# Local attention: weight transposes one round ahead of the contexts, norms one group later, and an FP4 input moved in front of the last gather

## Chip, cores and metric

One Trainium2 chip, one core. The metric is the device time of one launch in microseconds, median over several executions. TensorE does matmuls and transposes, ScalarE copies and activation functions, VectorE selection and elementwise work, GpSimd a few elementwise products; they run side by side and meet at semaphores.

## The reference, cut to what matters

Two layers over 2048 tokens of width 128. Layer 0 (a state space block and a mixture of experts) is untouched. Layer 1 is a local attention followed by an FP4 feed-forward:

```
h = layernorm(x)*(1+ca) + sa
q, v = relu(h @ encoder_query), relu(h @ encoder_value)    # 8 heads of 16
for each head:
    dist    = sqrt(sum(metric * (q[t-0..t-63] - q[t])**2) + 1e-8)
    keep the 32 nearest of the 64; infl = exp(-dist), normalised
    context = sum(infl * v) + gate * 0.1 * (q/|q|) @ (U @ V)
    out     = q * context
x = x + ga * (out @ decoder)
h = layernorm(x)*(1+cb) + sb
x = x + gb * fp4_linear(silu(fp4_linear(h, w_gate)) * fp4_linear(h, w_up), w_down)
```

`fp4_linear` quantises both operands in blocks of 16.

## The kernel before

Tokens lie in 16 tiles of 128, four to a chunk (`NCH` = 4). The local attention goes over `NBT` = 8 batches of 256 queries; a batch has four groups (`g`), a group two blocks of 32 queries for all 8 heads, which are four tiles of 128 rows and 96 columns.

TensorE (`window_tensor`): `distances(b)` makes the four groups' squared distances (L1816 to L1833, near_made) in two PSUM banks in turn. The loop over `b` waits for the normalised weights of batch b; for each group it transposes four weight tiles (L1869, weights_turned), waits for ScalarE's copy (w_T_ready) and makes the contexts (L1876, contexts_made); then it decodes a chunk after every second batch (L1843) and makes the distances of batch b+2. The norms of the queries (L1849) stand between distances 0 and 1.

ScalarE (`window_scalar`): `copy_near` copies each group's distances twice (L1718, L1720), `closeness` takes root and exponential of the batch (L1727, L1728), `scale_queries` prepares the queries of the batch after (L1748), and L1759 copies the transposed weights to SBUF in two buffers. After batch 0 stand a logarithm and an exponential over the norms (L1733, L1734).

VectorE (`window_vector`): per group, `fold` (L1566) and four rounds of MAX8 (L1584) and MATCH_REPLACE8 (L1588) find the 32 nearest; then 16 weightings (L1608), a reciprocal of the sums (L1614, sums_ready), and `window_out(b)`: the gather of the batch before (`gather`, L1671), and then by turns, for even b, the product with q for a chunk (L1627) and the FP4 input of an earlier chunk (`fp4_input`: layernorm rows L224 to L232 and ten steps of `quantise`, L1906 to L1915), for odd b the addition of a decoded chunk (L1636, L1638) with its layernorm statistics (L210 to L217). Two more calls of `window_out` follow the last batch. In batch 0, after group 0, the norms are read from PSUM (L1596, L1597).

GpSimd (`window_pool`): multiplies the weights by the reciprocals (L1657, weights_ready), and takes the layernorm's rstd of a chunk (L263). Before the first batch it makes two products for the Hebbian term (L1651, L1653).

The feed-forward (`fp4_tensor`, `fp4_scalar`, `fp4_vector`) transposes the quantised weights, makes gate and up tile by tile (L2036, copied by L1979 and L1980), multiplies and quantises them on VectorE (L1940, L1906 to L1915), and adds the result (L1950, L1952).

Of the kernel before, what the change touches and what calls it, by code (L numbers as in the profile page):

```python
# [21 lines left out]
P = 128  # L22
# [3 lines left out]
NCH = 4  # L26
# [32 lines left out]
WK = 96  # L59
# [50 lines left out]
def adaln_layers_kernel(nc, x_dram, pack_dram, out_dram):  # L110
    cols, widths = weight_columns()
    ctx = ExitStack()
    with ctx:
# [5 lines left out]
        def sem(name):  # L119
            if name not in sems:  # L120
                sems[name] = ctx.enter_context(nc.semaphore(name))
            return sems[name]
# [3 lines left out]
        def bank(n, width=512, at=0):  # L126
            return ps[:, n * 512 + at:n * 512 + at + width]
# [3 lines left out]
        def w(name, lo=0, hi=None, rows=P):  # L131
            n, at, width = cols[name]
            return packs[n][0:rows, at + lo:at + (width if hi is None else hi)]
# [19 lines left out]
        ident = w("ident")  # L153
# [1334 lines left out]
        v_win = D.take([NB, C])  # L1488
# [11 lines left out]
        weight = (scratch3[:, 0:16 * WK].rearrange("p (a b) -> p a b", a=16), weight_odd)  # L1500
        w_T = scratch3[:, 1536:1536 + 1024].rearrange("p (a b) -> p a b", a=2)
# [12 lines left out]
        NBT = NGR // 4  # L1514
# [4 lines left out]
        def window_vector(v, chain):  # L1519
# [37 lines left out]
            for b in range(NBT):  # L1557
                nb = near[:, b % 2, :, :]
                exact = EXACT if b == 0 else 0

                def fold(g):

                    v.wait_ge(sem("near_copied"), 4 * b + g + 1)
                    if 4 * g >= exact:
                        older, newer = (nb[:, 4 * g:4 * g + 4, k:k + BQ] for k in (0, FOLD))
                        v.tensor_tensor(newer, newer, older, ALU.max).then_inc(sem("folded"), 1)  # L1566
                        counts["folded"] += 1

                def values(i, rnd):

                    if i < exact:
                        return nb[:, i, :] if rnd == 0 else left_all[:, i, :]
                    return nb[:, i, BQ:WK] if rnd == 0 else left[:, i, :]

                fold(0)
                for g in range(4):
                    v.wait_ge(sem("folded"), counts["folded"])
                    removed = [0] * 4
                    for n in range(17):
                        rnd, i = n // 4, 4 * g + n % 4  # L1580
                        if n < 16:
                            if rnd > 0:
                                v.wait_ge(sem("taken"), removed[n % 4])
                            v.max(top8[:, i, :], values(i, rnd)).then_inc(sem("top8_ready"), 1)  # L1584
                        rnd, i = (n - 1) // 4, 4 * g + (n - 1) % 4
                        if n > 0 and (rnd < 3 or i < exact):
                            v.wait_ge(sem("top8_ready"), 64 * b + 16 * g + n)
                            v.match_replace(values(i, 1), top8[:, i, :], values(i, rnd), GONE).then_inc(sem("taken"), 1)  # L1588
                            counts["taken"] += 1
                            removed[i % 4] = counts["taken"]  # L1590
                        if n == 12 and g < 3:
                            fold(g + 1)
                    if b == 0 and g == 0:
                        v.wait_ge(sem("q_norm_ready"), NCH)
                        norms = ps[:, NORM_BANK * 512:NORM_BANK * 512 + T]
                        v.tensor_scalar(ctx_T[:, :], norms, 0.01, None, ALU.max).then_inc(sem("q_norm_held"), 1)  # L1596
                        v.tensor_scalar(heb_T[:, :], norms, 0.04, 0.1, ALU.is_gt, ALU.mult)\  # L1597
                            .then_inc(sem("q_norm_held"), 1)
                v.wait_ge(sem("taken"), counts["taken"])
                v.wait_ge(sem("top8_ready"), 64 * (b + 1))  # L1600
                v.wait_ge(sem("closeness_ready"), b + 1)
                for i in range(16):
                    o = weight[b % 2][:, i, :]
                    if i < exact:
                        v.scalar_tensor_tensor(o, left_all[:, i, :], 0.5 * GONE, o, ALU.is_lt, ALU.mult,
                                               accum_out=w_sum[:, i:i + 1]).then_inc(sem("tile_summed"), 1)
                    else:
                        v.scalar_tensor_tensor(o, nb[:, i, :], top8[:, i, 7:8], o, ALU.is_ge, ALU.mult,  # L1608
                                               accum_out=w_sum[:, i:i + 1]).then_inc(sem("tile_summed"), 1)
                v.wait_ge(sem("tile_summed"), 16 * (b + 1))  # L1610
                chain(v.tensor_scalar(w_sum[:, :], w_sum[:, :], 1e-8, None, ALU.add))
                if b > 0:
                    v.wait_ge(sem("weights_ready"), b)
                v.reciprocal(w_inv[:, :], w_sum[:, :]).then_inc(sem("sums_ready"), 1)  # L1614
                window_out(v, chain, b)
            for b in range(NBT, NBT + 2):
                window_out(v, chain, b)

        def window_out(v, chain, b):


            c = (b - 4) // 2
            if 1 <= b <= NBT:
                gather(v, chain, b - 1)
            if b % 2 == 0 and 0 <= c + 1 < NCH:
                part = ctx_T[:, (c + 1) * CH:(c + 2) * CH]
                v.tensor_tensor(part, part, q_T[:, PAD + (c + 1) * CH:PAD + (c + 2) * CH], ALU.mult)\  # L1627
                    .then_inc(sem("sparse_ready"), 1)
            if b % 2 == 0 and 0 <= c < NCH:
                fp4_input(v, chain, c)  # L1630
            c = (b - 3) // 2
            if b % 2 == 1 and 0 <= c < NCH:
                v.wait_ge(sem("decoded"), c + 1)
                rows = slice(4 * c, 4 * c + 4)
                d3 = h[:, rows, :]
                chain(v.tensor_tensor(d3, bank(6 + c % 2).rearrange("p (t c) -> p t c", c=C),  # L1636
                                      mod[:, 1, 2, :].unsqueeze(1).to_broadcast([P, 4, C]), ALU.mult))
                chain(v.tensor_tensor(x[:, rows, :], x[:, rows, :], d3, ALU.add))  # L1638
                layernorm_stats(v, c)
# [124 lines left out]
        def window_tensor(pe):  # L1764
# [73 lines left out]
            def decode(c):  # L1838
# [4 lines left out]
                    i = pe.matmul(bank(6 + c % 2, C, j * C), ctx_T[:, at:at + P], w("decoder"), start=True, stop=True)  # L1843
                i.then_inc(sem("decoded"), 1)

            distances(0)
            pe.wait_ge(sem("v_copied"), FIRST_VALUES)
            for c in range(NCH):
# [11 lines left out]
            for b in range(NBT):  # L1860
                pe.wait_ge(sem("weights_ready"), b + 1)
                if b >= 2:
                    pe.wait_ge(sem("contexts_used"), 2 * (b - 1))
                for g in range(4):
                    k = 4 * b + g
                    if k >= 2:
                        pe.wait_ge(sem("w_T_ready"), k - 1)
                    for i in range(4):
                        m = pe.transpose(bank(2 + k % 2, P, i * P)[0:WK, :], weight[b % 2][:, 4 * g + i, :], ident)  # L1869
                    m.then_inc(sem("weights_turned"), 1)  # L1870
                    pe.wait_ge(sem("w_T_ready"), k + 1)
                    for bl in range(2):
                        for p in range(4):
                            tile = 2 * bl + p // 2
                            at = tile * P + (p % 2) * 64
                            m = pe.matmul(bank(4 + b % 2, 64, (2 * g + bl) * 64)[32 * p:32 * p + 32, :],  # L1876
                                          v_win[0:WK, 2 * k + bl, 32 * p:32 * p + 32], w_T[0:WK, k % 2, at:at + 64],
                                          start=True, stop=True)
                    m.then_inc(sem("contexts_made"), 1)
                if b >= 2 and b % 2 == 0:  # L1880
                    decode(b // 2 - 1)
                if b + 2 < NBT:
                    distances(b + 2)
# [44 lines left out]
        def fp4_input(v, chain, c):  # L1928

            layernorm_rows(v, chain, c, h, 1, 3)  # L1930
            src, dst = (a[:, 4 * c:4 * c + 4, :].rearrange("p t c -> p (t c)") for a in (h, hn))
            quantise(v, chain, src, dst, w_tmp[:, 0:4 * C], w_scratch).then_inc(sem("rows_ready"), 4)
            v.wait_ge(sem("rows_ready"), NT * ROWS["e"] + 4 * (c + 1))
# [255 lines left out]
```

## Time and profile before

| | us |
|---|---|
| median of 3 executions | 1167.05 (1163.11 to 1179.84) |
| the profiled execution | 1172.01 |
| its span | 1170.2 |
| VectorE busy | 816.7 (70%) |
| TensorE busy | 826.7 (71%), mean granted clock 0.869 |
| ScalarE busy | 674.6 (58%) |
| GpSimd busy | 247.9 (21%) |

The local attention begins at about 803 us and its last gather ends at 1083.9; the feed-forward's first product on VectorE starts at 1104.72. Starts in a timeline are counted from the start of the span. The number in square brackets is the idle time of that engine just before the row, with what ended it.

### The profile page before, as it was taken

To read this page: it belongs to the slowest core of one execution; us is meant where nothing else is said; L and a number is where in the kernel's file an instruction comes from. 1 tells how busy PE (TensorE), PEld (TensorE's weight loads), DVE (VectorE), ACT (ScalarE), POOL (GpSimd) and SP (SyncE) were. 2 spreads that over 40 slices of the span, in tenths; PEclk is the share of its full clock that TensorE was granted. 3 is DMA by queue.
4 is the path that set the end of the run, shared out by engine and by line. 5 is a ranking of instruction groups with operands and counts; after the bars stand their busy time and mean duration, and the time that the engine had idled before them with its cause. 6 is when DMAs were issued, how large, how long until landed. Compare 5 with 4: busy or idle time off the path is not lost. (4 is left out here: it accounts for less than half of the span.)

```text
span 1170.2 us, 17172 instructions
## 1 busy us (share of the span) xinstructions
PE 826.7 (71%) x6027; PEld 408.1 (35%) x6027; DVE 816.7 (70%) x2741; ACT 674.6 (58%) x1075; POOL 247.9 (21%) x147
## 2 busy tenths in 40 slices
PE   2755667767765168889899989997775666664574
PEld 1212232323223012222222226555654454543354
DVE  6789999999998343432323324544898788997897
ACT  6584545555446357899999993323664444442331
POOL 3136967576640000000000000001030010101000
PEclk7876998989897579999999999998997777775787
DMA  5000000000002652010000000000000000000000
GB/s 208 0 1 0 1 1 0 1 0 1 0 1 55 100 114 43 1 29 1 1 1 1 2 1 1 1 1 1 2 2 1 3 1 2 2 2 1 1 10 27
DMA packets 14120, 18.11 MB, mean 15 GB/s; under 512 B 1118, under 2 KB 12830, under 8 KB 13774
## 3 DMA queue, kind: packets, MB, share of 16 engines
q1 hardware_dynamic: 14030, 16.97, 6.3%
q8 instruction: 49, 0.80, 0.3%
q14 instruction: 41, 0.34, 0.1%
HBM read 12.47 MB, written 4.49 MB: 14 GB/s over the span
## 5 line engine op out<-in xcount | busy, mean ns | idle before, releaser
L1150 ACT ACTIVATE arena<-ps 128x1024 f32<-128x1024 f32 (+3 forms) x320 | 261.2, 921 | 33.3 <-PE ps L1199 29.3
L811 POOL TENSOR_TENSOR arena<-arena 128x1024 f32<-128x1024 f32 x64 | 152.1, 2377 | 81.8 <-DVE arena L454 61.6
L1199 PE MATMUL ps<-arena 128*32 128x512 f32 (+3 forms) x1280 | 154.2, 554 | 16.1 <-DVE arena L1003 11.9
L454 DVE TENSOR_TENSOR_SCAN arena<-ps,arena 128x512 f32<-128x512 f32 x128 | 155.0, 1252 | 0.5 <-ACT ps L567 0.4
L745 PE MATMUL ps<-arena,pack 128*128 128x512 f32 x256 | 129.6, 630 | 2.7 <-DVE arena L461 2.7
L1178 PE MATMUL ps<-arena 51*128 51x512 bf16 (+3 forms) x640 | 101.9, 359 | 38.4 <-ACT arena L1150 21.1
L1003 DVE TENSOR_TENSOR arena<-arena 128x256 f32<-128x256 f32 x128 | 52.2, 424 | 93.3 <-ACT arena L1150 80.5
L567 ACT ACTIVATE ps<-arena 128x512 f32<-128x512 f32 x128 | 87.0, 689 | 42.0 <-DVE arena L454 41.7
L732 PE MATMUL ps<-arena 96*128 96x512 bf16 x128 | 42.2, 412 | 93.6 <-DVE arena L461 82.2
L553 ACT ACTIVATE arena<-ps 128x512 f32<-128x512 f32 x64 | 38.2, 597 | 79.6 <-PE ps L732 79.6
L1178 PEld LDWEIGHTS ps<-arena 51*128 51x128 bf16 x640 | 25.9, 94 | 161.3 <-ACT arena L1150 140.0
L461 DVE TENSOR_TENSOR arena<-arena,ps 128x1024 f32<-128x1024 f32 x64 | 78.2, 1222 | 3.6 <-PE ps L745 1.4
L270 POOL TENSOR_SCALAR ms<-ms 128x4 f32<-128x4 f32 x12 | 3.3, 278 | 362.3 <-DVE hn L306 342.7
L1584 DVE MAX8 top<-pack 128x8 f32<-128x64 f32 (+1 forms) x384 | 78.8, 219 | 0.0
L1876 PE MATMUL ps<-pack,arena 96*32 96x64 f32 x512 | 20.9, 314 | 75.5 <-ACT pack L1759 75.5
L745 PEld LDWEIGHTS ps<-arena,pack 128*128 128x128 f32 x256 | 52.0, 204 | 50.8 <-issue 38.8
L1718 ACT ACTIVATE arena<-ps 128x384 f32<-128x384 f32 x32 | 15.7, 490 | 76.8 <-PE ps L1833 76.8
L732 PEld LDWEIGHTS ps<-arena 96*128 96x128 bf16 x128 | 8.6, 99 | 143.2 <-DVE arena L461 126.4
L1415 ACT ACTIVATE arena<-ps 128x1024 f32<-128x1024 f32 (+1 forms) x24 | 22.5, 952 | 58.6 <-PE ps L1458 58.6
L1588 DVE MATCH_REPLACE8 pack<-top,pack 128x64 f32<-128x64 f32 (+1 forms) x260 | 55.2, 212 | 0.0
L1759 ACT ACTIVATE pack<-ps 96x512 f32<-96x512 f32 x32 | 18.8, 588 | 53.4 <-PE ps L1869 53.4
L1199 PEld LDWEIGHTS ps<-arena 128*32 128x32 f32 x1280 | 25.7, 109 | 60.8 <-DVE arena L1003 31.2
(300 smaller groups left out, 1590.7 us busy)
## 6 DMA issues: line engine op xcount, KB each, us to landing
arena<-k_parts_dram SPq DMA_DIRECT2D x48, 64.0 KB
arena<-q_parts_dram SPq DMA_DIRECT2D x48, 64.0 KB
pack<-in_pack_dram SPq DMA_DIRECT2D x1, 1600.0 KB, 9.8
q_parts_dram<-arena SPq DMA_DIRECT2D x4, 384.0 KB, 4.5
k_parts_dram<-arena SPq DMA_DIRECT2D x4, 384.0 KB, 10.3
pack<-in_pack_dram SPq DMA_DIRECT2D x1, 1238.5 KB, 12.3
out_dram<-x SPq DMA_DIRECT2D x4, 256.0 KB, 2.3
pack<-in_pack_dram SPq DMA_DIRECT2D x1, 833.5 KB, 4.8
```

The lines of the kernel that those rows point to most:

```text
L454: v.tensor_tensor_scan(states[:, it % 2, hf, :], bank(DECAY_BANK + hf), inflow[:, it % 2, hf * TC:(hf + 1) * TC], first, ALU.mult, ALU.add ...
L461: v.tensor_tensor(read[:, it % 2, :].rearrange("p (a t) -> p a t", a=2), states[:, it % 2, :, :], bank(C_BANK + it % 2).unsqueeze(1).to_br ...
L567: s.activation(bank(DECAY_BANK + hf), delta[:, hf, tok], ACT.Exp, scale=neg_a[:, NST * hf + n:NST * hf + n + 1]).then_inc(sem("decay_ready ...
L732: pe.matmul(dst, bc_sel[0:3 * 2 * NST, NST * which + n, :], bc_stack[0:3 * 2 * NST, c * TC:(c + 1) * TC], start=True, stop=True).then_inc( ...
L745: i = pe.matmul(bank(SUM_BANK + hf), ident, read[:, it % 2, hf * TC:(hf + 1) * TC], start=False, stop=n == NST - 1)
L811: g.tensor_tensor(inflow[:, it % 2, :].rearrange("p (a t) -> p a t", a=2), du[:, :, c * TC:(c + 1) * TC], b_wide[:, it % 2, :].unsqueeze(1 ...
L1003: v.tensor_tensor(own, own, keep[:, :].unsqueeze(1).to_broadcast([P, 2, P]), ALU.min)\
L1150: s.activation(probs[:, k % 4, :, q0:CH], b[:, :, q0:CH], ACT.Exp, scale=HD ** -0.5)\
L1178: i = pe.matmul(ps[:, at + j * CH + q0:at + (j + 1) * CH], k_stack[rows, slot, kt * P:(kt + 1) * P], q_stack[rows, qc % 2, slot, q0:CH], s ...
L1199: i = pe.matmul(ps[32 * hh:32 * hh + VW, ACC_BANK * 512 + q0:(ACC_BANK + 1) * 512], vp[:, kt, at:at + VW], probs[:, (2 * n + hh // 2) % 4, ...
L1584: v.max(top8[:, i, :], values(i, rnd)).then_inc(sem("top8_ready"), 1)
L1588: v.match_replace(values(i, 1), top8[:, i, :], values(i, rnd), GONE).then_inc(sem("taken"), 1)
```

## The change

In batch 0 the two operations on the norms stand after group 1 instead of group 0. On TensorE the loop body is split into `turn_weights(k)` and `contexts(k)`, and within a batch the transposes of round k+1 stand ahead of the contexts of round k. The FP4 input of chunk 2 stands in front of the last gather instead of behind the product that follows it.

```diff
-                    if b == 0 and g == 0:
+                    if b == 0 and g == 1:
                         v.wait_ge(sem("q_norm_ready"), NCH)
...
             c = (b - 4) // 2
+            if b == NBT:
+                fp4_input(v, chain, c)
             if 1 <= b <= NBT:
                 gather(v, chain, b - 1)
...
-            if b % 2 == 0 and 0 <= c < NCH:
+            if b % 2 == 0 and 0 <= c < NCH and b < NBT:
                 fp4_input(v, chain, c)
...
+            def turn_weights(k):
+
+                if k >= 2:
+                    pe.wait_ge(sem("w_T_ready"), k - 1)
+                for i in range(4):
+                    m = pe.transpose(bank(2 + k % 2, P, i * P)[0:WK, :], weight[k // 4 % 2][:, 4 * (k % 4) + i, :], ident)
+                m.then_inc(sem("weights_turned"), 1)
+
+            def contexts(k):
+
+                b, g = k // 4, k % 4
+                pe.wait_ge(sem("w_T_ready"), k + 1)
+                for bl in range(2):
+                    for p in range(4):
+                        at = (2 * bl + p // 2) * P + (p % 2) * 64
+                        m = pe.matmul(bank(4 + b % 2, 64, (2 * g + bl) * 64)[32 * p:32 * p + 32, :],
+                                      v_win[0:WK, 2 * k + bl, 32 * p:32 * p + 32], w_T[0:WK, k % 2, at:at + 64],
+                                      start=True, stop=True)
+                m.then_inc(sem("contexts_made"), 1)
...
-                for g in range(4):
-                    k = 4 * b + g
-                    if k >= 2:
-                        pe.wait_ge(sem("w_T_ready"), k - 1)
...
+                turn_weights(4 * b)
+                for k in range(4 * b, 4 * b + 4):
+                    if k + 1 < 4 * b + 4:
+                        turn_weights(k + 1)
+                    contexts(k)
```

## Rows read from the trace of the kernel before

**Rows 1.** VectorE's waits, 820 to 1110 us: total, times, longest.

```profile
DVE hn L1671 <- PE ps L1876: 17.1, 6, 7.5
DVE arena L1566 <- ACT arena L1718: 8.4, 3, 3.8
DVE hn L1596 <- PE ps L1849: 4.3, 1, 4.3
DVE h L224 <- POOL rstd L263: 1.1, 1, 1.1
DVE h L1636 <- PE ps L1843: 1.0, 1, 1.0
```

**Rows 2.** Timelines of VectorE and ScalarE, norms: start, length, what, idle before.

```profile
835.91 2.29 DVE L1596 TENSOR_SCALAR hn<-ps 128x2048 f32<-128x2048 f32 x1 [4.27 <-PE ps L1849]
...
840.43 1.91 ACT L1733 ACTIVATE hn<-hn 128x2048 f32<-128x2048 f32 x1 [0.27 <-DVE h L1597]
```

**Rows 3.** Timelines of TensorE and ScalarE, weights and contexts of batch 1.

```profile
895.62 0.64 PE L1869 MATMUL ps<-pack,arena 128*96 128x128 f32 x4
906.03 0.66 PE L1876 MATMUL ps<-pack,arena 96*32 96x64 f32 x16 [9.77 <-ACT pack L1759]
906.62 1.09 PE L1869 MATMUL ps<-pack,arena 128*96 128x128 f32 x4
...
913.69 0.50 PE L1816 MATMUL ps<-bandb,identb 128*128 128x384 bf16 x1
...
905.41 0.57 ACT L1759 ACTIVATE pack<-ps 96x512 f32<-96x512 f32 x1
907.75 0.59 ACT L1759 ACTIVATE pack<-ps 96x512 f32<-96x512 f32 x1 [1.77 <-PE ps L1869]
```

**Rows 4.** Stretches (start:end, length, busy of each engine, PEclk, DMA): chain, two groups of distances.

```profile
905.40:913.70 8.30, 5.62 (x77) 3.60 (x78) 6.03 (x50) 2.35 (x5) 2.03 (x1) 0.50 0.01 3
913.70:918.30 4.60, 4.60 (x62) 3.80 (x59) 1.66 (x3) 0.00 (x0) 0.73 (x1) 0.54 0.00 0
918.30:920.90 2.60, 2.60 (x62) 2.23 (x59) 1.94 (x17) 0.87 (x2) 0.00 (x0) 1.00 0.00 0
```

**Rows 5.** Timeline of VectorE, end of batch 2.

```profile
911.34 0.25 DVE L1614 RECIPROCAL w_inv<-w_sum 128x16 f32<-128x16 f32 x1
913.83 1.00 DVE L1671 SCALAR_TENSOR_TENSOR hn<-ps,pack,hn 128x256 f32<-128x256 f32 x2 [2.23 <-PE ps L1876]
914.87 0.69 DVE L1627 TENSOR_TENSOR hn<-hn,arena 128x512 f32<-128x512 f32 x1
918.92 0.29 DVE L1566 TENSOR_TENSOR arena<-arena 128x128 f32<-128x128 f32 x1 [3.37 <-ACT arena L1718]
```

**Rows 6.** Timeline of VectorE, end of batch 3.

```profile
946.25 0.69 DVE L1636 TENSOR_TENSOR h<-ps,mod 128x512 f32<-128x512 f32 x1 [1.04 <-PE ps L1843]
...
950.43 0.29 DVE L1566 TENSOR_TENSOR arena<-arena 128x128 f32<-128x128 f32 x1 [1.24 <-ACT arena L1718]
```

**Rows 7.** Timelines of GpSimd and VectorE, end of batch 6.

```profile
1036.24 2.75 POOL L1657 TENSOR_TENSOR pack<-pack,w_inv 128x1536 f32<-128x1536 f32 x1 [21.88 <-DVE w_inv L1614]
...
1038.31 1.23 DVE L1627 TENSOR_TENSOR hn<-hn,arena 128x512 f32<-128x512 f32 x1
```

**Rows 8.** Timelines of TensorE, VectorE and ScalarE, last contexts to first feed-forward product.

```profile
1073.36 1.09 PE L1869 MATMUL ps<-pack,arena 128*96 128x128 f32 x4 [7.23 <-POOL arena L1657]
...
1084.71 2.07 PE L1843 MATMUL ps<-pack,hn 128*128 128x128 f32 x8 [1.85 <-DVE hn L1627]
...
1082.92 1.00 DVE L1671 SCALAR_TENSOR_TENSOR hn<-ps,pack,hn 128x256 f32<-128x256 f32 x2 [7.54 <-PE ps L1876]
...
1096.67 1.12 DVE L224 TENSOR_SCALAR h<-x,mv,rstd 128x128 f32<-128x128 f32 x4 [1.12 <-POOL rstd L263]
...
1104.72 1.62 DVE L1940 TENSOR_TENSOR arena<-arena 128x1408 f32<-128x1408 f32 x1
...
1096.17 0.46 ACT L1980 ACTIVATE arena<-ps 128x352 f32<-128x352 f32 x1
```

More of the change, by code:

```diff
@@ L1863, in window_tensor @@
                     pe.wait_ge(sem("contexts_used"), 2 * (b - 1))
-                for g in range(4):
-                    k = 4 * b + g
-                    if k >= 2:
-                        pe.wait_ge(sem("w_T_ready"), k - 1)
[L1868 to L1879, printed above, removed]
+                turn_weights(4 * b)
[3 more added lines that the diff above has]
+                    contexts(k)
                 if b >= 2 and b % 2 == 0:
```

## Prediction

> **What bounds the kernel now.** I read the busy line first, then VectorE's list of waits, then the timelines of each engine from 820 us on, because the edits touch only the second layer's local attention and its seam to the FP4 feed-forward. All times are us of the profiled execution unless a median is named. VectorE is busy 70% of the span, but from the first selection to the first feed-forward product (831 to 1105) it stands still only in the waits of [rows 1], some 32 us in all: 17.1 for the matmuls of contexts before a gather (six waits: 1.61, 2.23, 2.30, 2.30, 1.12 and 7.54), 8.4 for the first copied group of a batch's distances (3.83, 3.37, 1.24), 4.3 for the norms, 1.1 for the last rstd and 1.0 for a decoded chunk. None of the edits changes VectorE's work. So the change is worth what it takes out of this list, less what it puts in, and no more than about 32.
>
> The waits come from a ring through TensorE and ScalarE [rows 3]: distances of batch b+2 (913.69 to 926.0, 12.3 us, from the starts of its first matmul and of the next transposes), then ScalarE's last copy, closeness and query scaling until its first weight copy (9.8 us, seen as TensorE's idle 9.77), then four rounds of copy, contexts, transposes (905.41 to 913.69, 8.3 us). That is 30.4 per batch (31.5 with a decode). VectorE's own share is 22.95 for selection and weighting (918.92 to 941.90) plus 1.7 to 10.3 at the batch's end. So VectorE waits in batches 1 to 3; from batch 4 on, where FP4 input (8.0 us) joins it, it is itself the later one, until the last batch has nothing to cover the contexts.
>
> **Edit 1, norms after group 1 rather than 0.** The two operations on the norms waited 4.27 for TensorE [rows 2]. Group 1's selection (4.65 us) now fills that wait: 831.63 + 4.65 = 836.3, after the norms' matmul. The pair ends at 840.8 instead of 840.4, so ScalarE's logarithm, which waited for nothing else [rows 2], and all of the ring behind it slip 0.37. VectorE's 4.3 us are not kept: it would only wait longer at the first gather, which the ring sets. They may go even earlier, as the weighting of batch 0 would now run beside GpSimd's products for the Hebbian term. Cost 0.37, gain 0.
>
> **Edit 2, transposes one round ahead.** Per batch the same 16 transposes and 32 context matmuls. From [rows 3]: copy to contexts 0.62, contexts to transposes 0.59, transposes to the next copy 1.13; in the old order these stand in line (2.35 per round). In the new order two rounds are transposed before ScalarE's first copy, inside the 9.8 us wait, where they cost nothing in six batches. With the first copy at 0: contexts 0 at 0.62, transposes 2 at 1.21, contexts 1 at 2.2, transposes 3 at 2.8, the last copy at about 3.95, last contexts at 4.55, end near 5.15. Four transposes cost TensorE 0.85 to 1.09 (their modelled length), so the chain ends at 5.0 to 5.25 instead of 8.28: **3.1 us less per batch**. In the last batch nothing hides the first transposes; there it is 9.4 to about 6.4, also 3.
>
> TensorE's clock: in the chain the granted clock is 0.50, that is 1.2 GHz, after the 9.8 us pause; the first group of distances still has 0.54 and takes 4.6 us, the next runs at 1.00 (2.4 GHz) in 2.6 [rows 4]. So the clock came back inside the first group, behind a chain that was broken by a pause of 0.68 us ahead of each round of contexts. The new chain is nearly unbroken, so the rise should come earlier, near the start of the distances. Of the 2.0 us that the slow group costs, w is saved: bounds 0 and 1.9, I take 1.3, nearer to the unbroken case. The Trainium skill (TensorE: Matmul & The Clock Gate, Loop structure matters more than you think) puts a loop with a long wait ahead of its matmuls among those that run cold; the row agrees for the chain, and by it alone w would be 0.
>
> **Edit 3, FP4 input of chunk 2 before the last gather.** Before: 7.54 of wait, gather, product, then FP4 input (8.04), under which decode of chunk 3 is hidden [rows 8]. Now FP4 input fills the wait, but it comes directly after chunk 2's statistics and waits for GpSimd's rstd, 1.12 by the same wait in [rows 8]; and decode stands bare: 2.24 from product to the add, as at decode of chunk 0 (gather's product to matmul 0.06, matmul at 944.07 to the add at 946.25 [rows 6]). The contexts need about 9.3 from the end of the last reciprocal, VectorE comes to the gather after 4.98 + 1.12 + 8.04 = 14.1, so no wait is left there, even with the old chain (12.4). Net 7.54 - 1.12 - 2.24 = **4.2**. Queued behind the later decode are the FP4 weight transposes and the gate and up matmuls, whose first four copies end 11.9 after the decode's start (1084.71 to 1096.63 [rows 8]). VectorE's first product comes 2.18 + 4.06 + 8.05 = 14.3 after it: covered by 2.4. On the SP queue nothing moves; GpSimd's queue keeps its order.
>
> **A loss that the shorter ring brings.** Where VectorE no longer waits for a gather, its next operation with two SBUF inputs falls beside GpSimd's weight multiply (2.75 us). Batch 6 shows it: the product took 1.23 instead of 0.69 and ended 0.55 after the multiply did [rows 5, 7]; the add of batch 5 took 1.79 and ended the same 0.54 after its own. So such an operation ends no earlier than 3.4 after the reciprocal. The Trainium skill (SBUF — State Buffer, Who interferes with whom) says that a VectorE instruction with two SBUF inputs and a GpSimd one that reads SBUF block each other fully, the later waiting; the row agrees, and this rule speaks against the change.
>
> **The sum, as VectorE's lead over the old trace.**
> - Near group of batch 2: the ring leads by 3.1 - 0.37 = 2.7, and w: 4.0. VectorE takes that over, having waited before.
> - Gather 1: the wait of 2.23 goes, 1.7 comes from the block (old end of the product 3.97 after the reciprocal, new 3.4) [rows 5, 7]: +0.55, 4.55.
> - Near group of batch 3: 3.37 go [rows 5]; the ring leads by 5.8 + 2w = 8.4, enough: 7.9.
> - Gather 2 and add 0: 7.29 from reciprocal to statistics become 4.91, as in batch 5, where nothing was waited for: +2.4, 10.3.
> - Near group of batch 4: 1.24 go [rows 6], 11.5.
> - Gather 3: 4.03 become 3.4: +0.6, 12.1. Gather 5: its 1.12 go, but the product still ends with the multiply [rows 7]: 0.
> - Batch 7 and the seam: +4.2, **16.3**.
> From there to the end VectorE's order is unchanged. 1172.0 - 16.3 = 1155.7; the median shown is 1167.05, 0.4% under the profiled execution, so 1167.05 x 1155.7 / 1172.0 = **1150.8**. With w = 0 the same steps give 13.7 (1153.4), with w = 1.9 they give 16.9 (1150.2). Were there no block at all, the leads are 4.0, 8.4, 11.5, 12.8, 15.0, 16.6 and 20.8: 1146.3.
>
> **Rivals.**
> - *Hand-overs eat the chain's saving.* The transposes ahead wait for the copy two rounds before, and contexts queue behind them; if a round still costs 2.35, only edit 3 is left, less 0.37: 3.8, 1163.3. For it: each engine is in order. Against it: by [rows 3] ScalarE's copy (0.59) and TensorE's two steps (1.6) overlap. Half of it would give 13, 1154.
> - *The block costs less*, since it may be a matter of which engine starts first: up to 1146.3.
> - *The tail is late.* If the chain from decode to the fourth gate copy stretched from 11.9 past 14.3, VectorE waits at its first feed-forward product; with TensorE at 1.2 GHz throughout it was 11.9 already, so at most 1 or 2 us: 1152.5.
> - *Slower than before:* the clock. The long pause stays and the busy stretch ahead of the distances shrinks from 8.3 to 5. If the granted clock stayed at 0.50 through all four groups, distances take 18.3 instead of 12.3 and the ring grows by 6.0 - 3.1 = 2.9 per batch. At gather 5 the ring would be 5 x 2.9 - 2.7 = 11.8 late; edit 3 returns 4.2: 7.6 slower, 1174.6. It decides from distances of 16.8 us, low clock into the third group. Against it: in every batch the second group already had 1.00 [rows 4].
>
> **How the numbers follow.** Forecast, with w from 0 to 1.9: 0.62. Smaller block: 0.13. Hand-overs: 0.12. Late tail: 0.09. Slower by the clock: 0.04. The range 1144 to 1157.5 takes in the forecast with its bounds, the case without a block, half a lost chain saving and the late tail, with 2 us for the scatter of the medians (1163.1 to 1179.8 in the runs shown); it leaves out the full first rival and the slow one. 2% is 23.3 us, about what a measurement of this kernel can tell from no change; no case reaches it on either side, only scatter does: faster 0.07, within 0.91, slower 0.02.
>
> **What would show it.** Norms: idle before them gone, logarithm 0.4 later. Chain: first weight copy to the first distances about 5.1, first group of distances nearer 3 than 4.6. Waits for contexts on VectorE left only at the first gather, if there. Products and adds behind a reciprocal of 1.2 to 2.4 instead of 0.69. At the seam: a wait for rstd of 1.1, none before the last gather, one of 2.2 for the decode, first product at about 1088.4. Wrong if TensorE's chain stays above 7, if the near group of batches 3 and 4 is still waited for by over 1, or if a new wait stands before the first product.

## The result and the profile after

| | before | after |
|---|---|---|
| median (20 executions each) | 1170.84 (1161.68 to 1179.84) | 1158.62 (1151.51 to 1199.51) |
| profiled execution | 1172.01 | 1157.19 |
| first selection to first feed-forward product | 825.15 to 1104.72, 279.6 | 821.24 to 1089.14, 267.9 |

The ratio of the executions is 0.9902 (95% interval 0.9883 to 0.9921): some 11.5 us faster, where 16.3 were forecast. The profiles agree with it: between VectorE's first selection and its first feed-forward product, where all three edits act, **11.7 us** went. The other 3.1 us between the two spans (1170.2 and 1155.4) lie outside it: the first selection begins 3.9 us earlier, and what follows the first feed-forward product takes 0.8 us longer. In all profiles told of here the first selection begins anywhere from 815.6 to 830.1, with the same instructions ahead of it. So that stretch is the measure in what follows, and I call it the stretch. (One of the changed kernel's 20 executions, with a granted clock of 0.74, is left out of the ratio.)

VectorE's waits after, 800 to 1110 us, those that answer to [rows 1]:

```profile
DVE arena L1566 <- ACT arena L1720: 6.1, 3, 4.4
...
DVE h L1638 <- PE ps L1845: 2.6, 2, 2.2
DVE h L224 <- POOL rstd L263: 2.2, 2, 1.1
...
DVE hn L1673 <- PE ps L1863: 0.8, 1, 0.8
```

The 17.1 us for contexts have become 0.8, the 4.3 for the norms are gone. But 8.4 for the first group of distances have only become 6.1, the largest of them longer than before (4.4 against 3.8). Here the result and the forecast part.

The chain of batch 1 on TensorE and ScalarE, answering to [rows 3]:

```profile
890.93 1.08 PE L1853 MATMUL ps<-pack,arena 128*96 128x128 f32 x8
901.34 0.66 PE L1863 MATMUL ps<-pack,arena 96*32 96x64 f32 x16 [9.33 <-ACT pack L1761]
901.93 1.09 PE L1853 MATMUL ps<-pack,arena 128*96 128x128 f32 x4
902.95 0.66 PE L1863 MATMUL ps<-pack,arena 96*32 96x64 f32 x16
903.53 1.09 PE L1853 MATMUL ps<-pack,arena 128*96 128x128 f32 x4
904.55 1.41 PE L1863 MATMUL ps<-pack,arena 96*32 96x64 f32 x32
905.89 0.50 PE L1818 MATMUL ps<-bandb,identb 128*128 128x384 bf16 x1
...
900.72 1.05 ACT L1761 ACTIVATE pack<-ps 96x512 f32<-96x512 f32 x2
```

Two rounds are transposed before the pause, then contexts and transposes follow each other with no gap: 5.17 us from the first copy (900.72) to the distances (905.89), against 8.28. And the clock, for [rows 4] (behind start:end, and leaving out the counts in brackets, the seventh number is PEclk):

```profile
900.70:905.90 5.20, 4.46 (x73) 2.96 (x74) 5.11 (x44) 2.25 (x5) 0.00 (x0) 0.50 0.01 3
905.90:910.70 4.80, 4.80 (x62) 3.88 (x59) 4.16 (x9) 0.00 (x0) 2.75 (x1) 0.51 0.01 2
910.70:913.30 2.60, 2.60 (x62) 2.23 (x59) 1.91 (x16) 0.87 (x2) 0.00 (x0) 1.00 0.00 0
```

Although TensorE is busy for 4.46 of 5.2 us in the chain, the whole first group of distances still runs at 1.2 GHz (0.51) and takes 4.8 us, where the profile before had 4.6. A second profile of the kernel before, told of below, has 4.8 as well.

VectorE behind the reciprocal of batch 2, for [rows 5], and GpSimd beside it, for [rows 7]:

```profile
906.73 0.91 DVE L1673 SCALAR_TENSOR_TENSOR hn<-ps,pack,hn 128x256 f32<-128x256 f32 x2
907.68 2.52 DVE L1629 TENSOR_TENSOR hn<-hn,arena 128x512 f32<-128x512 f32 x1
911.35 0.29 DVE L1566 TENSOR_TENSOR arena<-arena 128x128 f32<-128x128 f32 x1 [1.16 <-ACT arena L1720]
...
906.89 2.75 POOL L1659 TENSOR_TENSOR pack<-pack,w_inv 128x1536 f32<-128x1536 f32 x1 [26.41 <-DVE w_inv L1614]
```

The gather waits no more, but the product takes 2.52 instead of 0.69 and ends at 910.20, 0.56 after GpSimd's multiply. The seam, for [rows 8]:

```profile
1065.10 1.11 DVE L224 TENSOR_SCALAR h<-x,mv,rstd 128x128 f32<-128x128 f32 x4 [1.12 <-POOL rstd L263]
...
1073.14 1.00 DVE L1673 SCALAR_TENSOR_TENSOR hn<-ps,pack,hn 128x256 f32<-128x256 f32 x2
1074.18 0.69 DVE L1629 TENSOR_TENSOR hn<-hn,arena 128x512 f32<-128x512 f32 x1
1077.04 0.69 DVE L1638 TENSOR_TENSOR h<-ps,mod 128x512 f32<-128x512 f32 x1 [2.17 <-PE ps L1845]
...
1089.14 1.62 DVE L1951 TENSOR_TENSOR arena<-arena 128x1408 f32<-128x1408 f32 x1
```

No wait stands before the last gather; 1.12 for the rstd and 2.17 for the decode have come in its place, and none before the feed-forward's first product.

The leads, counted from the first selection, show where the 4.6 us stayed away. The last two columns belong to a second profile of the kernel before, taken with the experiments, and to the forecast's sum with w = 0:

| VectorE at | before | after | lead | forecast | lead over the second profile | forecast with w = 0 |
|---|---|---|---|---|---|---|
| near group of batch 2 | 63.47 | 62.61 | 0.9 | 4.0 | 2.9 | 2.7 |
| near group of batch 3 | 93.77 | 90.11 | 3.7 | 7.9 | 6.2 | 5.8 |
| near group of batch 4 | 125.28 | 118.48 | 6.8 | 11.5 | 9.7 | 8.9 |
| end of the reciprocal of batch 5 | 183.21 | 175.76 | 7.5 | 12.1 | 10.4 | 9.5 |
| end of the reciprocal of batch 7 | 245.32 | 237.83 | 7.5 | 12.1 | 10.4 | 9.5 |
| first feed-forward product | 279.57 | 267.90 | 11.7 | 16.3 | 14.6 | 13.7 |

3.1 of the 4.6 are already missing at the first row; from batch 4 on every step is as forecast. Against the second profile the leads follow the forecast with w = 0 to 0.9 us or better. Which of the two profiles is the fair one is the matter of G below.

### The profile page after: what moved, and what is told of

Same layout as the page of the kernel before. It is cut to its first block and busy times, and to the rows that moved or that the text cites. A ratio compares the mean times of both kernels' runs of the same rounds, so it can differ in the third digit from the quotient of the medians.

```text
span 1155.4 us, 17172 instructions
## 1 busy us (share of the span) xinstructions
PE 831.1 (72%) x6027; PEld 412.7 (36%) x6027; DVE 827.7 (72%) x2741; ACT 673.6 (58%) x1075; POOL 247.9 (21%) x147
## 5 line engine op out<-in xcount | busy, mean ns | idle before, releaser
L263 POOL TENSOR_TENSOR rstd<-var,mhalf 128x4 f32<-128x4 f32 x16 | 16.9, 1058 | 130.1 <-DVE var L217 129.7
```

## Experiments

Each was profiled for its stretch and, except for the second profiles of the kernel before and of edit 1 alone, timed against the kernel before: 6 executions each, 12 for edit 1 and edit 3 alone. They ran on three chips (the kernel before had medians of 1173.7, 1176.1 and 1171.7 us there). A ratio compares executions on one chip; stretches are compared across chips. G is the length of the third group of batch 1's distances (TensorE's first work after a pause of 5.45 or 5.65 us), which turned out to matter.

| kernel | stretch | G | ratio (95% interval) |
|---|---|---|---|
| before, first and second profile | 279.6, 282.5 | 4.1, 4.8 | 1 |
| changed, first | 267.9 | 4.8 | 0.9902 (0.9883 to 0.9921) |
| changed, second | 266.9 | 4.8 | 0.9867 (0.982 to 0.9913) |
| edit 1 alone, twice | 281.6, 282.6 | 4.8, 4.8 | 1.0002 (0.9976 to 1.0029) |
| edit 2 alone | 268.7 | 4.8 | 0.9861 (0.9812 to 0.991) |
| edit 3 alone | 275.3 | 4.0 | 0.9968 (0.9938 to 0.9998) |
| edits 2 and 3 | 264.8 | 4.1 | 0.9860 (0.981 to 0.991) |
| changed, TensorE's pauses filled | 262.6 | 4.8 | 0.9816 (0.9775 to 0.9857) |
| changed, multiply of one column | 261.0 | 4.8 | 0.9820 (0.979 to 0.985) |
| changed, reciprocal later | 263.3 | 4.8 | 0.9829 (0.979 to 0.9868) |
| filled and later | 254.9 | 4.8 | 0.9768 (0.9732 to 0.9804) |
| filled further and later | 253.4 | 2.6 | 0.9794 (0.9754 to 0.9833) |

**Edit 2 alone.** The TensorE part of the diff, norms and FP4 input as before.

> Edit 2 alone: transposes one round ahead, norms and FP4 input as before. Measure: the stretch from VectorE's first selection (first MAX8) to its first feed-forward product, 279.6 us in the kernel before and 267.9 in the changed one. Theory A (the ring is 3.1 us shorter per batch, the clock's rise in the first group of distances is left where it was): leads of 3.1, 6.2 and 9.3 over three rings, less the block by GpSimd's multiply, and 3 more before the last gather: stretch about 267 to 270. Theory B (the clock's rise comes 0.5 us later per batch because of the edit): each first group of distances at 4.8 instead of 4.4 us, stretch about 270 to 272.

Stretch 268.7, in the range of A, though with B's 4.8 in batches 2 and 3: the first groups of batches 2 to 7 are 4.8, 4.8, 3.8, 4.2, 3.5 and 4.0, the same as in the changed kernel to 0.05. It keeps a wait of 4.32 before the last gather, 3.2 less than before, which is the shorter chain there. By the ratio, 0.9861, this edit carries nearly all of the change.

**Edit 1 alone.**

```diff
-                    if b == 0 and g == 0:
+                    if b == 0 and g == 1:
```

> Edit 1 alone on the kernel before. Theory A: VectorE's wait of 4.3 us goes and comes back as a block of batch 0's weighting beside GpSimd's Hebbian products and as a longer wait at the first gather; the ring slips 0.4: stretch 279.6 to 280.3. Theory B: the move delays the second batch's distances and with them the clock's rise there by a full group's worth: stretch 281 or more. Rival C: the 4.3 us are kept: 275.5.

Stretch 281.6, at first sight 2 us slower, which is B's number. The ratio, 1.0002 (0.9976 to 1.0029, so no more than some 3 us either way), says no change. What became of VectorE's 4.3 us shows in the changed kernel's batch 0:

```profile
846.69 4.59 DVE L1605 SCALAR_TENSOR_TENSOR pack<-pack 128x96 f32<-128x96 f32 x1
...
846.54 4.62 POOL L1655 TENSOR_TENSOR h<-h,arena 128x2048 f32<-128x2048 f32 x1
```

One weighting of 128 x 96 elements, 0.25 us otherwise, takes 4.59 (4.60 in the run of edit 1 alone), until GpSimd's Hebbian product has ended. The wait was traded for a block.

**Edit 3 alone.** The two lines of `window_out`, on the kernel before.

> Edit 3 alone on the kernel before. Theory A: 7.5 us of wait before the last gather go, 1.1 for rstd and 2.2 for the decode come: stretch 4.2 us shorter, 275.4. Rival: the later start of the FP4 weight transposes and gate matmuls makes VectorE wait at its first feed-forward product: 1 to 2 us less gained, 276.5 to 277.5.

275.3 is 4.3 less than 279.6: A, with 1.12 for rstd and 2.17 for the decode, and no wait at the first feed-forward product. The ratio, 0.9968 (some 3.7 us), agrees.

**The changed kernel once more.**

> The changed kernel once more, for the scatter of the clock's rise. Theory A (where the rise falls in the first group of distances is scatter): the first groups differ from the 4.80, 4.79, 5.68, 4.18 and 5.4 us of the first profile by up to 1 us in both directions, stretch 266 to 270. Theory B (the edit fixes them late): the same lengths within 0.1 us and the stretch 267.9.

266.9, first groups 4.64, 4.62, 3.72, 4.14, 3.51 and 3.98. In the first profile they are 4.80, 4.79, 3.81, 4.18, 3.54 and 4.00; the 5.68 and 5.4 in the expectation had taken in the decode of 1.87 us ahead of the group. They moved by 0.2 at most, so neither the scatter of 1 us nor fixed lengths within 0.1: small drifts between two profiles of this kernel.

**Edits 2 and 3 without edit 1; the kernel before and edit 1 once more.**

> The changed kernel with edit 1 undone: edits 2 and 3 alone. From the run of edit 2 alone (stretch 268.7, a wait of 4.3 before the last gather) edit 3 should take 4.3 and give 1.1 and 2.2: 267.7. Theory A (edit 1 is worth nothing either way): 267 to 268, ratio as the changed kernel's. Rival (edit 1 costs 1 to 2 us through the ring): 265.5 to 266.5.

> The kernel before once more. Theory A (the clock's rise in the second half of batch 1's distances, 4.1 us for the third group in one profile and 4.8 in six others of kernels with the same instructions up to there, is scatter of the execution): another value between 3.3 and 4.8, and with 4.8 a stretch of about 281 to 282 instead of 279.6. Rival (an edit sets it): 4.1 and 279.6 again.

> Edit 1 alone once more, whose stretch was 281.6 with a third group of 4.8 us. Theory A (scatter): the same stretch as the kernel before whenever that group is as long, so 279.5 to 282. Rival (edit 1 costs 2 us through a later rise): 281.6 again while the kernel before stays at 279.6.

The kernel before came out at 282.5 with G = 4.8, where its first profile had 279.6 with 4.1; edit 1 alone at 282.6 with 4.8. Both are half a us above what was expected; with equal G they differ by 0.1. Without edit 1 the changed kernel's stretch was 264.8, below the ranges of both theories, but with G = 4.1, and the later first groups were short too (4.09, 4.34, 3.57 in batches 2 to 4).

So the profiles have to be paired by the last two groups of batch 1's distances, the third (G) and the fourth. Then the change is worth the same in every pair:

| the last two groups | without edits 2 and 3 | with edits 2 and 3 | difference |
|---|---|---|---|
| 4.8 and 3.4 | before, second: 282.5 | changed, first: 267.9 | 14.6 |
| 4.8 and 2.8 | edit 1 alone, first: 281.6 | changed, second: 266.9 | 14.7 |
| 4.1 and 2.6 | before, first: 279.6 | edits 2 and 3: 264.8 | 14.8 |

Edit 1 adds or takes nothing by itself, as the pairs with it and without it agree. Whether it has a hand in G is not settled. With it, G was 4.8 in all eight profiles that leave the pause ahead of G unfilled, behind a pause of 5.65 us; without it, behind a pause of 5.45, G was 4.0 or 4.1 in three of five and 4.8 in two (both values on each of two chips). If edit 1 makes the long G more frequent, it costs up to the 3 us between 279.6 and 282.5 at times. The ratios, 0.9860 without it against 0.9902 and 0.9867 with it, don't settle that. G at 1.2 GHz throughout, in the second profile of the kernel before, and the starts of the first and second group of batch 2's distances, 4.81 us apart (4.80 in the changed kernel; batch 3 has 4.81 and 4.79):

```profile
848.50:853.30 4.80, 4.75 (x57) 3.87 (x57) 4.80 (x34) 0.75 (x2) 4.72 (x2) 0.50 0.00 0
...
887.31 0.50 PE L1816 MATMUL ps<-bandb,identb 128*128 128x384 bf16 x1
...
892.12 0.50 PE L1816 MATMUL ps<-bandb,identb 128*128 128x384 bf16 x1
```

**TensorE's pauses filled.** To find what the clock is worth by itself:

```diff
+            def fill(count, at):
+                for _ in range(count):
+                    pe.matmul(bank(at), w("hblk"), q_sq[:, PAD:PAD + CH], start=True, stop=True)
+            FILL = (1, 9, 9, 9, 9, 9, 6, 0)
...
+            fill(3, 3)
             pe.wait_ge(sem("heb_ready"), 1)
...
+                    if k == 4 * b:
+                        fill(FILL[b], 6 + (b - 1) // 2 % 2)
                     contexts(k)
```

> The changed kernel with idle TensorE time filled: matmuls of 128x512 into a free PSUM bank, whose results nobody reads, stand between the second transposes and the first contexts of batches 0 to 6 (1, 9, 9, 9, 9, 9, 6 of them, 0.92 us each) and three ahead of batch 0. Theory A (the clock's term w was the mis-sized one: the pause ahead of the chain sets it, nearly unbroken work of 4.5 us does not bring it back): chain and first group of distances now run at 1.00, the chain ends about 1.7 earlier and the group takes 2.6 instead of 4.2 to 4.8, VectorE's waits of 4.4, 1.2, 0.4 and 0.5 us for distances and decode shrink to some 1: stretch 267.9 to 261 or 262. Rival (more work on TensorE only delays the contexts, the clock stays): 268 to 272.

262.6, 0.6 above the range of A. The filled pause ahead of batch 1's chain, the chain, the first group of distances behind it, and TensorE's timeline:

```profile
892.30:902.00 9.70, 8.09 (x29) 3.44 (x30) 9.70 (x89) 9.64 (x15) 0.00 (x0) 1.00 0.00 1
901.80:904.90 3.10, 2.71 (x73) 1.91 (x74) 3.01 (x26) 1.69 (x4) 0.00 (x0) 1.00 0.02 5
904.80:907.40 2.60, 2.60 (x67) 2.21 (x57) 2.57 (x23) 0.00 (x0) 0.00 (x0) 1.00 0.00 0
```

```profile
892.38 7.89 PE L1859 MATMUL ps<-arena,pack 128*128 128x512 f32 x18
901.87 0.43 PE L1870 MATMUL ps<-pack,arena 96*32 96x64 f32 x16 [1.61 <-ACT pack L1761]
902.23 0.64 PE L1853 MATMUL ps<-pack,arena 128*96 128x128 f32 x4
...
904.86 0.34 PE L1818 MATMUL ps<-bandb,identb 128*128 128x384 bf16 x1
```

With the pause filled the clock stays at 1.00. Four transposes take 0.64 instead of 1.09, the chain from the first contexts to the distances 2.99 instead of 4.55, the first group of distances 2.6 instead of 4.8, and of VectorE's waits between first selection and seam one is left, 1.5 us. The ring is shorter by the clock alone, with some eight superfluous us of matmuls in the pauses of batches 1 to 5 and fewer in the others. The 2.2 us of the first group are the term w at its full size; they came from filling the pause, not from the denser chain. Batch 5 shows the other side: there TensorE stood idle for 10.69 us ahead of the transposes, and the granted clock was 0.52 from 993.0 to 1003.2. It was back by the distances, whose first group took 2.6 like all the others.

**GpSimd's multiply cut to one column of 96.** It leaves out the normalisation of the other 95 columns of the weights.

```diff
-                g.tensor_tensor(nb, nb, w_inv[:, :].unsqueeze(2).to_broadcast([P, 16, WK]), ALU.mult)\
+                g.tensor_tensor(nb[:, :, 0:1], nb[:, :, 0:1], w_inv[:, :].unsqueeze(2), ALU.mult)\
```

> The changed kernel, GpSimd's multiply of the weights by the reciprocals cut to one column of 96 (the weights are then not normalised). Theory A (VectorE's two-input operations behind the reciprocal are blocked until that multiply ends): the products of 2.5 us and the adds of 1.8 and 1.4 us fall back to 0.7, 5 to 6 us of stretch go from batch 4 on, where VectorE has no other wait; those of batches 2 and 3 turn into waits for distances: 262 to 263. Rival (the long products have another cause, PSUM or TensorE at the same time): unchanged, 267 to 268.

261.0, some 6 to 7 less, and 1 below the range of A. The second profile of the changed kernel, which reaches the near group of batch 4 at the same time (117.4 and 117.5 us after the first selection), needs 5.9 more; from that point on 5.8 went, as forecast. GpSimd's instruction takes 0.23 and the products are 0.69 again:

```profile
965.90 0.23 POOL L1659 TENSOR_TENSOR pack<-pack,w_inv 128x16 f32<-128x16 f32 x1 [23.08 <-DVE w_inv L1614]
...
L1629 DVE TENSOR_TENSOR hn<-hn,arena x2: 692/692/693, 966.7 to 1025.9; 128x512 f32<-128x512 f32 x2
```

**The reciprocal later**, a remedy that keeps the arithmetic:

```diff
                 fold(0)
+                if b > 0:
+                    v.wait_ge(sem("folded"), counts["folded"])
+                    invert(b - 1)
...
-                if b > 0:
-                    v.wait_ge(sem("weights_ready"), b)
-                v.reciprocal(w_inv[:, :], w_sum[:, :]).then_inc(sem("sums_ready"), 1)
+                if b == NBT - 1:
+                    invert(b)
```

> The changed kernel with the reciprocal, which starts GpSimd's multiply, moved behind the next batch's first fold (batch 7's stays). Theory A (the block): product and add run before the multiply at 0.69, the multiply runs beside MAX8 and MATCH_REPLACE8, which read one input: 1.83 us less in batches 4 and 6, 1.1 in batch 5, nothing kept in batches 2 and 3, where the distances are waited for: stretch 262.5 to 263.5. Rival (the weights come later, so TensorE's transposes of the batch and with them the ring slip by 3 us): 267 or more.

263.3, in the range of A: the blocks of batches 4 to 6 are gone, those of 2 and 3 turned into waits for distances (2.88 and 1.20 instead of 1.16 and 0.50).

**Both, and both with the last pause filled too** (`if b == 1 and g == 2: fill(5, 3)` in `distances`).

> Both: idle TensorE time filled and the reciprocal moved. Theory A: VectorE is then nearly without waits until the seam, so also the blocks of batches 2 and 3 (1.8 and 0.7) turn into time: 6 and 7.3 us together, stretch 254 to 256, the fastest of all. Rival (one gain is hidden by the other): 259 to 262.

> The fastest so far (TensorE filled, reciprocal moved; stretch 254.9) with five more filling matmuls in the pause of 5.7 us before the third group of batch 1's distances. Theory A: the clock stays at 1.00 there too, that group takes 2.6 instead of 4.8 us, the ring reaches batch 2 some 3 us earlier and VectorE's last wait for distances (1.6) goes: 253 to 253.5. Rival (batch 0's weighting, blocked by GpSimd's Hebbian products, is by then as late as the distances): 254.9, no change.

254.9 and 253.4; in the latter G is 2.6 and VectorE has three waits left from the first selection on, all at the seam or at the start:

```profile
DVE h L224 <- POOL rstd L263: 2.2, 2, 1.1
DVE h L1646 <- PE ps L1855: 2.2, 1, 2.2
DVE top L1593 <- ACT arena L1728: 1.3, 1, 1.3
```

The two remedies together give more than their sum (4.6 and 5.3 alone, 13.0 together), because with each alone the other's gain is partly waited away. The ratios of the two kernels overlap, with the better one on the side of the longer stretch, so the last 1.5 us are shown by one pair of profiles only.

## Why the prediction was wrong

The time fell outside the range, 1158.6 against 1144 to 1157.5, though faster as forecast and by the mechanism forecast for the chain and the seam. The forecast as a ratio was 0.9861; the measured 0.9902 and 0.9867. That the second lies so near doesn't speak for the sum, as one of its terms, the clock's, was too large by 2.6 us. Of the 4.6 us missing in the stretch, 2.9 go to the profile that the sum started from (279.6 instead of 282.5) and 1.7 to the sum (a gain of 14.6 in the first pair above instead of 16.3): 2.6 for the clock's term, less 0.9 by which the other steps gave a little more than forecast.

- **Norms: right.** Gain nothing, at equal G. The slip was 0.2 us instead of 0.37 (the logarithm starts 15.28 us after the first selection before, 15.48 after). The place where the 4.3 us went was named as possible, the block by GpSimd's Hebbian product, and it is what happened (4.59 in one instruction).
- **Transposes ahead: right.** 3.1 us per batch forecast, 8.28 to 5.17 measured. That rules out the rival of the hand-overs.
- **The clock, w: wrong, and the step that failed.** It was taken as 1.3 us per batch of 0 to 1.9, on the argument that the nearly unbroken chain would bring the clock back by the start of the distances. Measured, the first groups are 4.80 and 4.79 in batches 2 and 3. The profile that I worked from had 4.24 and 4.57 there, so against it w was -0.6 and -0.2, below the lower bound; the second profile of the kernel before had 4.81 and 4.81, so against it w was 0 (and 0.3 in batch 4, 4.09 to 3.81). The edit left the first groups nearly where they were. With w = 0 the prediction's own sum gave 13.7. The filled kernel shows what sets them here: with the pause ahead filled they take 2.6 us, while the denser chain behind the unfilled pause did next to nothing for them. The Trainium skill (TensorE: Matmul & The Clock Gate, Loop structure matters more than you think) puts a loop with a long wait before its matmuls among those that run cold; the chain at 0.50 and the first group at 0.51 agree with it. I set it aside for a guess from one row.
- **One profile taken as exact.** The ring's lead at batch 2 was 0.9 instead of 2.7 (without w). G was 4.1 in the profile I worked from and 4.8 in the one after, and the fourth group was slow in part, together 1.5 us (batch 1's last two groups 8.2 against 6.7); most of the rest is the first group of batch 2, 4.24 against 4.80. Two profiles of the kernel before differ by as much.
- **The block by GpSimd's multiply: right.** Products ending 3.4 after the reciprocal, measured 3.39 in batch 2. That rules out the rival of a smaller block. The Trainium skill (SBUF — State Buffer, Who interferes with whom) says that two-input VectorE operations and GpSimd ones that read SBUF exclude each other; 2.52 against 0.69, and 0.69 again with the multiply cut, agree with it.
- **The seam: right.** 4.2 forecast, 4.2 in the changed kernel (7.5 to 11.7 in the table), 4.3 alone. The late tail didn't come, nor did the slow rival: the second group of distances took 2.6 us in every batch from 2 on.
- **The level.** 1167.05 was the median of three executions; over 20 it is 1170.84. That alone moves the forecast to 1154.6, inside the stated range still. With w = 0 as well the sum gives 1157.2, against 1158.6 measured.
- **The signs.** Of those that the prediction named against itself, one came: the near group of batch 3 was still waited for by over 1 us (1.16). The first group of distances was to be nearer 3 than 4.6 and was 4.8. One reading was off and carries no term: the first selection starts at 825.15, not at 831.

What stays open: why G comes out at 4.1 in one profile and at 4.8 in another of the same kernel, whether edit 1 makes the longer one more frequent, and so how much of the gain in the median it takes away.

## What to carry to other kernels

Shortening a chain behind a long pause shortened only the chain here: the clock had fallen in the pause, the work after the chain stayed as slow as before, and the denser chain didn't change that. When waits leave an engine, look at which of its two-input operations will now meet GpSimd, and move the start of GpSimd's work instead; and before a forecast to a few us, compare a local stretch over two profiles of the same kernel, and pair profiles whose starting conditions agree.

## What the hardware showed that I had not expected

- Behind batch 1's pause TensorE stayed at 1.2 GHz through 5.2 us of chain, busy for 4.46 of them, and 4.8 us of unbroken distances; with the pauses filled by matmuls the first groups of batches 2 to 7 all took 2.6 us.
- The same instructions behind the same pause of 5.45 us took 4.1 us in one profile of the kernel before and 4.8 in the other, and the stretch followed: 279.6 and 282.5.
- A VectorE instruction of 128 x 96 elements with two SBUF inputs took 4.59 us beside one GpSimd product of 4.62; the one right before it took 0.25.
- Some eight us of superfluous matmuls in each of five pauses, and fewer in the others, made the kernel faster: 267.9 to 262.6 in the stretch.
